# Fourier layers of a vision tower: mode products in twelve short runs, later last transposes, and a bank of its own for the fourth inverse fill

### Which function is being tuned?

```python
h = layer_norm(x @ fc0_w + fc0_b, ln0_g, ln0_b)
for i in range(4):                                  # h is (image, channel, 64, 64)
    x_ft = rfft2(h)                                 # 12 x 12 low modes at either end of the first axis
    out_ft[:, :, :12, :12] = einsum('bixy,ioxy->boxy', x_ft[:, :, :12, :12], w1[i])
    out_ft[:, :, -12:, :12] = einsum('bixy,ioxy->boxy', x_ft[:, :, -12:, :12], w2[i])
    x1 = irfft2(out_ft, s=(64, 64))
    x2 = einsum('bchw,oc->bohw', h, conv_w[i]) + conv_b[i]
    h = layer_norm(x1 + x2, ln_g[i], ln_b[i])       # over the channels
    if i < 3: h = gelu(h)
h = gelu(h @ fc1_w + fc1_b); h = gelu(h @ fc2_w + fc2_b)
h = (h @ fc3_w + fc3_b)[..., 0]                     # then the transformer
```

### What does the change do?

The mode products of a slot, which ran as six halves of a fill (two at the end of step 7, then two each in steps 0 and 1 of the next slot), run as twelve quarters of a fill from step 7 to step 2, at four places in a step, two of which are new: between `convolve` and `conv_modes`, and ahead of `add_var`. The last two transposes (f = 3) leave step 7 and are issued in step 0 of the next slot, behind its first scale load. The fourth inverse fill goes to bank 7 rather than bank 3, is issued with the third in step (6, 1), and ScalarE and VectorE take it as their first work of step 7. Bank 7 had held the second half's variance sums, which now share bank 6 with the first half's, so the sums of each half wait for the read of the half before.

```diff
--- before.py
+++ after.py
@@ -207,7 +207,8 @@
 
     logit_ps, bias_ps = bank[5], bank[7]
 
-    var_ps = [bank[6][:, 0:VARS], bank[7][:, 0:VARS]]
+    var_ps = bank[6][:, 0:VARS]
+    half_ps = (bank[2], bank[3], bank[2], bank[7])
 
     names = ("first_in norm_in late_in early_step fc0_ready late_step fold_w centered vary_done vary_act vary_dve spec_stored "
              "mixed_loaded tok_stored x_loaded x_high x_split "
@@ -258,6 +259,12 @@
 
         return 0 <= g < FORWARD
 
+    def takes(g, t):
+        return (TAKE_INVERSE_AT if g <= FORWARD else LAST_TAKE_AT).get(t, ()) if has_inverse(g + 2) else ()
+
+    def first_takes(g, t):
+        return TAKE_INVERSE_FIRST_AT.get(t, ()) if g <= FORWARD and has_inverse(g + 2) else ()
+
     def inverses(g, t, late):
         return (INVERSE_AT if g <= FORWARD else LAST_INVERSE_AT).get((t, late), ()) if has_inverse(g + 2) else ()
 
@@ -275,14 +282,18 @@
         return dev[:, n * CHUNK:(n + 1) * CHUNK]
 
 
-    TURN_AT = {4: 0, 5: 1, 6: 2, 7: 3}
-
-    MIX_AT = {(0, 0): ((1, 0),), (0, 1): ((1, 1),), (1, 0): ((2, 0),), (1, 1): ((2, 1),)}
-    FIRST_MIX_AT = NCH - 1
+    TURN_AT = {4: 0, 5: 1, 6: 2}
+
+    MIX_PARTS = (range(0, 4), range(4, 7), range(7, 10), range(10, KX))
+    MIX_AT = {(7, 1): ((0, 0),), (7, 3): ((0, 1),), (8, 0): ((0, 2),), (8, 1): ((0, 3),),
+              (8, 2): ((1, 0),), (8, 3): ((1, 1),), (9, 0): ((1, 2),), (9, 1): ((1, 3),),
+              (9, 2): ((2, 0),), (9, 3): ((2, 1),), (10, 0): ((2, 2),), (10, 1): ((2, 3),)}
     FORWARD_Y_AT = {(1, 1): 0, (2, 0): 1, (2, 1): 2, (3, 0): 3}
     FORWARD_W_AT = 4
     VARY_AT = {5: 0, 6: 1}
-    INVERSE_AT = {(5, 1): (0,), (6, 0): (1,), (6, 1): (2,), (7, 0): (3,)}
+    INVERSE_AT = {(5, 1): (0,), (6, 0): (1,), (6, 1): (2, 3)}
+    TAKE_INVERSE_AT, LAST_TAKE_AT = {5: (0,), 6: (1, 2)}, {6: (0, 1, 2, 3)}
+    TAKE_INVERSE_FIRST_AT = {7: (3,)}
     LAST_INVERSE_AT = {(6, 0): (0, 1), (6, 1): (2, 3)}
     MIX_BANKS = ((0, 2), (1,))
 
@@ -413,6 +424,8 @@
             for t in range(NCH):
                 if 0 <= NCH * g + t + AHEAD < NCH * SLOTS:
                     load_scale(NCH * g + t + AHEAD)
+                if t == 0 and has_forward(g - 1):
+                    turn(g - 1, T_FILLS - 1)
                 if t in STORE_AT:
                     of, half = (g, 1) if STORE_AT[t] == 0 else (g + 1, 0)
                     if 0 <= of < SLOTS:
@@ -454,12 +467,12 @@
                     pe.wait_ge(s["mix_low"], len(MIX_BANKS) * FORWARD)
 
                     pe.wait_ge(s["fc2_act"], FC2_BEFORE)
-            if f >= 2:
-
-                pe.wait_ge(s["inv_half"], D_FILLS * gd + f - 1)
+            if f == 2:
+
+                pe.wait_ge(s["inv_half"], D_FILLS * gd + 1)
             mv = mixed[:].bitcast(F16).rearrange("p (o m e) -> p e o m", e=2, o=8)
             for j in range(2):
-                mm = product(inv_ps[f % 2][0:SK * QI, j * 256:(j + 1) * 256],
+                mm = product(half_ps[f][0:SK * QI, j * 256:(j + 1) * 256],
                              lambda e: mv[:, e, 2 * f + j, :],
                              lambda e: inv_w[:, e * 256:(e + 1) * 256])
             mm.then_inc(s["inv_half_ps"], 1)
@@ -471,13 +484,13 @@
                 pe.wait_ge(s["norm_in"], n_loads["norm_in"])
 
             half, n = divmod(t, HALF_NCH)
-            if n == 0 and g > 0:
-                pe.wait_ge(s["var_read"], 2 * g + half - 1)
+            if n == 0 and 2 * g + half > 0:
+                pe.wait_ge(s["var_read"], 2 * g + half)
             for x in range(2):
                 row = x * VAR_ROWS + n * WQ
                 for j in range(4):
                     c = (t % SQ) * CHUNK + j * 2 * VARS + x * VARS
-                    mm = nc.tensor.matmul(var_ps[half][CH * j:CH * (j + 1), :],
+                    mm = nc.tensor.matmul(var_ps[CH * j:CH * (j + 1), :],
                                           mean_sel[:, CH - WQ - row:2 * CH - WQ - row], squares[:, c:c + VARS],
                                           start=(n == 0 and x == 0), stop=(n == HALF_NCH - 1 and x == 1))
             mm.then_inc(s["var_added"], 1)
@@ -562,26 +575,23 @@
                 nc.tensor.matmul(turn_ps[b][:, 0:HALF * QI], t[:], spec_v[:, h * HALF:(h + 1) * HALF, :],
                                  start=True, stop=True).then_inc(s["vary_done"], 1)
 
-        def mix(g, n, half):
+        def mix(g, n, part):
 
             layer, f = g // nq, MIX_ORDER[n]
-            if (n, half) == (0, 0):
+            if (n, part) == (0, 0):
                 pe.wait_ge(s["vary_act"], 2 * (g + 1))
                 pe.wait_ge(s["vary_dve"], 2 * (g + 1))
                 pe.wait_ge(s["centered"], 4 * (layer + 1))
                 if has_inverse(g + 3):
 
                     pe.wait_ge(s["inv_half"], D_FILLS * (g + 3 - nq + 1) - 1)
-            if (n, half) == (1, 0) and has_inverse(g + 3):
-
-                pe.wait_ge(s["inv_half"], D_FILLS * (g + 3 - nq + 1))
-            for k in (range(0, 7), range(7, KX))[half]:
+            for k in MIX_PARTS[part]:
                 for j in range(4):
                     m = (4 * f + j) * KX + k
                     mm = nc.tensor.matmul(mix_out(f)[32 * j:32 * j + 32, k * NV * QI:(k + 1) * NV * QI],
                                           mix_w[layer % 2][:, m * CH:(m + 1) * CH],
                                           variants[:, m * NV * QI:(m + 1) * NV * QI], start=True, stop=True)
-            if half == 1:
+            if part == len(MIX_PARTS) - 1:
                 mm.then_inc(s["mix_done"], 1)
 
         def head(i, pairs):
@@ -660,9 +670,6 @@
 
         def spectral(g, t, late):
 
-            if has_forward(g - 2) and not has_last_modes(g - 2):
-                for n, half in MIX_AT.get((t, late), ()):
-                    mix(g - 2, n, half)
             if has_forward(g - 1):
                 if (t, late) in FORWARD_Y_AT:
                     forward_y(g - 1, FORWARD_Y_AT[t, late])
@@ -672,21 +679,29 @@
                     vary(g - 1, VARY_AT[t])
             for f in inverses(g, t, late):
                 inverse_w(g + 2, f)
-            if (t, late) == (FIRST_MIX_AT, 1) and has_forward(g - 1) and not has_last_modes(g - 1):
-                for half in range(2):
-                    mix(g - 1, 0, half)
+        def mixes(g, t, place):
+
+            for of, at in ((g - 1, t), (g - 2, t + NCH)):
+                if has_forward(of) and not has_last_modes(of):
+                    for n, part in MIX_AT.get((at, place), ()):
+                        mix(of, n, part)
 
         for g in range(-1, SLOTS):
             following = g + 1 < SLOTS
             for t in range(NCH):
                 if following:
                     convolve(g + 1, t)
+                mixes(g, t, 0)
+                if following:
                     conv_modes(g + 1, t)
+                mixes(g, t, 1)
                 if t > 0 and following:
                     add_var(g + 1, t - 1)
                 if t == 0 and g >= 0:
                     add_var(g, NCH - 1)
+                mixes(g, t, 2)
                 spectral(g, t, 0)
+                mixes(g, t, 3)
                 spectral(g, t, 1)
                 if g > FORWARD:
                     if t == 0 and g > FORWARD + 1:
@@ -694,8 +709,8 @@
                     head(g - FORWARD - 1, pairs_at(t))
             if has_forward(g - 1) and has_last_modes(g - 1):
                 for n in range(MIX_FILLS):
-                    mix(g - 1, n, 0)
-                    mix(g - 1, n, 1)
+                    for part in range(len(MIX_PARTS)):
+                        mix(g - 1, n, part)
         turn_tokens(nq - 2)
         head(nq - 1, range(HEAD_SLOTS))
         turn_tokens(nq - 1)
@@ -707,7 +722,7 @@
 
                 act.wait_ge(s["conv_done"], 8 * (g - 1))
             act.wait_ge(s["inv_half_ps"], D_FILLS * (g - nq) + f + 1)
-            act.activation(half_view(g, 0, f), inv_ps[f % 2][0:SK * QI, :].rearrange(
+            act.activation(half_view(g, 0, f), half_ps[f][0:SK * QI, :].rearrange(
                 "p (e x j) -> p e x j", e=2, x=WQ * 4), ACT.Copy).then_inc(s["inv_half_high"], 1)
 
         def square(g, t):
@@ -803,6 +818,8 @@
         for g in range(-1, SLOTS):
             following = g + 1 < SLOTS
             for t in range(NCH):
+                for f in first_takes(g, t):
+                    half_high(g + 2, f)
                 if g >= 0:
                     gelu_high(g, t)
                 if following:
@@ -824,9 +841,8 @@
                         take_spectra(g - 1, 1)
                     if t in VARY_AT:
                         take_variants(g - 1, VARY_AT[t])
-                for late in range(2):
-                    for f in inverses(g, t, late):
-                        half_high(g + 2, f)
+                for f in takes(g, t):
+                    half_high(g + 2, f)
                 if g > FORWARD:
                     head(g - FORWARD - 1, pairs_at(t))
             if has_forward(g - 1) and has_last_modes(g - 1):
@@ -846,7 +862,7 @@
```

(11 more changed lines are left out.)

### What did one profiled run look like?

How to read it: one execution, slowest core, us unless ns; L and a number is a source line. 1 busy time by engine, 2 the same in 40 slices (tenths; PEclk the granted TensorE clock), 3 DMA queues, 4 the chain that set the end, 5 groups by cost and what they waited for, 6 DMA issues and landing times.

```text
span 1183.2 us, 31065 instructions; the slowest of 8 cores (1174.3 to 1183.2 us)
## 1 busy us (share of the span) xinstructions
PE 917.2 (78%) x12953; PEld 592.3 (50%) x12953; DVE 575.4 (49%) x1083; ACT 637.5 (54%) x1118; POOL 496.0 (42%) x737
## 2 busy tenths in 40 slices
PE   5347897887888788888898888888894692975837
PEld 2124565675667566766676663332121352444724
DVE  4345554654556465556654652233103467446357
ACT  2245665664666566556665668788982521532220
POOL 3984367643568543687343532233200610320010
PEclk9556688996989899989888988999986555555558
DMA  6368787668776778876667744544422000000000
GB/s 159 81 122 133 169 155 153 129 119 177 126 172 125 129 142 161 183 147 125 135 121 145 127 119 123 126 105 114 125 49 63 7 1 1 1 1 1 1 0 10
DMA packets 216320, 120.67 MB, mean 102 GB/s; under 512 B 183586, under 2 KB 184914, under 8 KB 216180
## 3 DMA queue, kind: packets, MB, share of 16 engines
q1 hardware_dynamic: 216180, 118.68, 48.7%
HBM read 61.60 MB, written 10.89 MB: 61 GB/s over the span
## 4 chain that ended last, share of the span: by engine, by line
PE 37%; DVE 17%; ACT 17%; issue 9%; POOL 7%; SPq 6%; DMA 6%; ACTq 0%; DVEq 0%; POOLq 0%
PE bank L203 15%; ACT dev L729 4%; SPq L371 4%; ACT rows L786 4%; DVE dev L880 3%; PE bank L619 2%; POOL hidden L1099 2%; DMA scale<-rstd_dram 2%; ACT squares L718 2%; PE bank L1314 2%; DVE half_inv L862 2%; PE bank L581 2%; PE bank L606 2%; PE bank L480 2%; ACT half_inv L710 1%
## 5 line engine op out<-in xcount | busy, mean ns | idle before, releaser
L1099 POOL TENSOR_TENSOR hidden<-dev,hidden 128x512 f16<-128x512 f32 x160 | 189.8, 1186 | 359.0 <-ACT hidden L733 359.0
L729 ACT ACTIVATE dev<-dev,shift,gain 128x512 f32<-128x512 f32 x160 | 130.5, 816 | 220.5 <-DVE dev L880 220.5
L872 DVE TENSOR_SCALAR dev<-bank,bias 128x512 f32<-128x512 f32 x160 | 119.6, 748 | 158.7 <-PE bank L203 158.1
L880 DVE TENSOR_TENSOR dev<-dev,scale 128x512 f32<-128x512 f32 x160 | 129.1, 808 | 125.1 <-DMA scale<-rstd_dram 124.4
L718 ACT ACTIVATE squares<-dev 128x512 f32<-128x512 f32 x160 | 99.4, 621 | 76.4 <-DVE dev L872 75.8
L203 PE MATMUL bank<-inv_y,half_inv 104*128 104x256 f16 x768 | 120.4, 299 | 23.2 <-DVE half_inv L862 23.2
L203 PE MATMUL bank<-fwd_y,rows 128*128 128x52 f16 x1536 | 108.1, 230 | 34.0 <-DVE spec_y L884 20.1
L203 PEld LDWEIGHTS bank<-inv_y,half_inv 104*128 104x128 f16 x768 | 98.7, 149 | 65.9 <-DVE half_inv L862 30.4
L203 PE MATMUL bank<-hidden,conv_w 128*128 128x512 f16 x384 | 120.3, 427 | 1.1 <-issue 1.1
L203 PEld LDWEIGHTS bank<-fwd_y,rows 128*128 128x128 f16 x1536 | 100.8, 167 | 40.8 <-DVE spec_y L884 21.8
L480 PE MATMUL bank<-squares,mean_sel 128*32 128x64 f32 x2560 | 79.3, 249 | 40.0 <-ACT squares L718 37.1
(11 more groups left out here) (264 smaller groups left out, 1545.8 us busy)
## 6 DMA issues: line engine op xcount, KB each, us to landing
scale<-rstd_dram SPq DMA_DIRECT2D x160, 256.0 KB, 3.9
mix_w<-in_mix_w SPq DMA_DIRECT2D x16, 624.0 KB, 6.2
mix_w<-hidden SPq DMA_DIRECT2D x132, 64.0 KB, 2.0
rstd_dram<-rstd SPq DMA_DIRECT2D x160, 32.0 KB
spec_dram<-stage SPq DMA_DIRECT2D x32, 156.0 KB, 3.6
mixed<-spec_dram SPq DMA_DIRECT2D x16, 312.0 KB, 3.3
variants<-hidden SPq DMA_DIRECT2D x60, 64.0 KB, 2.0
rows<-hidden SPq DMA_TRANSPOSE x128
```

Source lines behind the costliest of these rows:

```text
L729: act.activation(chunk, chunk, ACT.Gelu if 1 <= P < LAYERS else ACT.Identity, bias=shift[:, P:P + 1], scale=gain[:, P:P + 1]).then_inc(s[" ...
L872: dve.tensor_scalar(dev_chunk(g, t), conv_bank(g, t)[:], 1 / W_SCALE, bias[:, P:P + 1], ALU.mult, ALU.add).then_inc(s["dev_ready"], 1)
L880: dve.tensor_tensor(d, d, scale[n % SCALES][:], ALU.mult).then_inc(s["normed"], 1)
L1099: pool.tensor_tensor(state[:, QCOLS + t * CHUNK:QCOLS + (t + 1) * CHUNK], dev_chunk(g, t), state[:, t * CHUNK:(t + 1) * CHUNK], ALU.subtra ...
```

### How long did it take before?

| What | Value |
|---|---|
| median of 3 runs | 1187.51 us |
| profiled execution, its time | 1185.07 us |
| profiled execution, its span (slowest core) | 1183.2 us |
| TensorE busy | 917.2 us (78%) |
| ScalarE, VectorE, GpSimd busy | 637.5, 575.4, 496.0 us |
| chain of waits by engine | TensorE 37%, VectorE 17%, ScalarE 17%, issue 9%, GpSimd 7%, SyncE's queue 6%, DMA 6% |
| transposes' issue (L371) in that chain | 4% |
| mode products (L581), matmul | 61.0 us busy, 4992 records |
| TensorE busy in the slot from 551 to 591 us | 34.21 of 40 us, granted clock 0.87 |

### What did the forecast say?

TensorE, busy about 34 of some 40 us per slot, was taken as the tightest engine. Gains of 1.0, 0.5 and 0.4 us sum to 1.9 us in about 12 slots, near 22 us: 1166 us, range 1144 to 1186.

### Did it help?

Change in run time: +1.8%.

The changed kernel takes 1207.22 us (median of 4 runs, 1202.88 to 1211.34) against 1187.24 us for the kernel before beside it. The ratio is 1.0175, with a 95% interval of 1.0116 to 1.0233. The profiled execution's slowest core has a span of 1202.1 us.

A forecast was written before the change was run, and what follows sets the result against it.

The forecast's parts named there:

- the inverse part: Fourth inverse fill with its own bank and earlier take: 2.8 us per slot of waits nearly go, 1.0 us kept.
- the move of the transposes: Last transposes behind the third chunk's scale load: its scaling no longer waits 2.34 us; only some 0.4 us counts.
- strongest way to the other side: Row transforms wait 1.5 to 2.5 us per slot for later transposes; slots lose 0.8 us more each; 1200 us.
- waits of 1.12 and 1.68 us per slot: At a slot's end, the fourth inverse fill and next inverse convolution start late; both waits should nearly go.
- the wait for the third fill's take: First product run, now ahead of the variance sums, must wait for this take; gives back about 1 us.
- this delay, at 0.7 us: The fourth inverse fill's earlier take delays the slot's eighth chunk by 0.7 us.
- The shorter product runs: Between longer matmuls, instruction supply should keep up: half of 15.5 us idle inside mode products, 0.5 us per slot.
- The single bank for the variance sums: Variance sums in one bank should wait for nothing, as the read comes well ahead of the next sums.

### Why was the prediction wrong?

**The main cause of the measured outcome is the late place of the last two transposes.** With these alone moved back to step 7, and the product runs and the inverse part as changed, the kernel took 1183.8 us, 0.9991 of the kernel before, against 1207.22 us and 1.0175 for the whole change. With these alone moved in the kernel before, it took 1199.74 us, a ratio of 1.0131. Two effects make the place costly: the rows land later and hold up the row transforms, and the transposes' issue and traffic cost time in the late place even where nobody waits for their rows (told below, with the product runs). The row transforms need the last transposes' rows. Take as marker VectorE's first read of variance sums in a slot; the early half of a slot is from there to the next such read, the late half is the rest. Behind the scale load the transposes' issue ended 3.67 us after the marker rather than 2.82 us, and the first row transform started at 7.10 us rather than 6.11 us. The first effect sets the time of the changed kernel: with 48 product matmuls per slot left out, the transform still started at 6.99 us, the wait for rows was 64.6 us in 14 slots, and the ratio was 1.0208. In the kernel before with only the transposes moved, the transform also started 1.07 us later (6.09 us instead of 5.02), but TensorE's wait for rows was only 0.26 us per slot, and its idle time without a shown releaser grew from 1.75 to 2.25 us; how the two effects share that loss stays open.

**The prediction took the move of the transposes for a gain of 0.4 us per slot; this is the step that failed, in its sign.** The runs showed a loss in its place: late against early transposes, with the rest of the change in both, made the slot's early half 1.64 us longer. The prediction read two things rightly: the transposes occupied the issuing queue for 2.97 us ahead of a scale load, and a scaling waited 2.34 us for that load. The scaling's wait went: the third chunk's scaling started 4.61 us behind the marker and not at 5.85 us. It also said that TensorE was still on products and row transforms then. But those row transforms are what waits for the transposes. The scaling behind the load had slack: with the transposes moved back it started at 7.37 us, and the kernel was 1.84 points faster than the changed one (a point is 1% of the time before). The row transform had almost none: it followed the end of the transposes' issue by 3.8 us before the change and by 3.4 us after it, and 3.4 us is also what it took with the 48 product matmuls left out, where every row transform waited for rows. The prediction had that wait as its strongest way to the other side, with row transforms waiting 1.5 to 2.5 us per slot (1.21 us was measured in the early half) and 1200 us, and gave a loss of over 1% a chance of 0.07. The kernel before showed 5.0 us of this wait in three slots on its slowest core, and 0.8 to 1.8 us on the other seven. Such a small sum was read as distance; it was a path about to become the longest.

**The inverse part was kept at 1.0 us per slot, of which the runs show nothing in the time.** The mechanism was right: the waits of 1.12 and 1.68 us per slot went, 36.8 us became 1.3 us, and the wait for the third fill's take gave back 1.3 us per slot where about 1 us was forecast (18.2 us in 14 slots). With this part alone the slot's late half fell from 18.47 to 17.25 us, but the early half grew from 20.95 to 22.13 us, and the ratio was 0.9979 (0.9949 to 1.0010). The mis-sized step is the assumption that a slot's halves add up. The late half ended earlier, the last transposes did not come earlier with it, and the row transforms began 6.16 us behind the marker instead of 5.02 us. The traces show what kept the transposes back (slots 5 to 14; with this part alone, cores 4 to 7). Counted from the variance read that starts the late half, the slot's eighth chunk was scaled at 13.27 us instead of 12.73, GpSimd finished its low half at 16.79 us instead of 16.15, and the transposes, which need it, were issued at 16.98 us instead of 16.64. The forecast had this delay, at 0.7 us, and did not follow it to the transposes.

**The shorter product runs were to halve a stall of 15.5 us; the stall doubled to 31.6 us.** With inverse part and early transposes, six halves of a fill gave a ratio of 0.9979 and twelve quarters 0.9991, the same within their intervals, and the early half had 2.46 and 1.77 us of such stalls. So short runs shorten the stalls a little, and no time comes of it. From 150 to 830 us, in the mean of eight cores, the stalls in front of products were 14.5 us before, 34.3 us with the inverse part alone, 25.8 us with the short runs added, and 31.5 us with the late transposes as well. In the changed kernel they end 1.46 us (median of 148; 1.3 to 1.6 us for eight in ten) after the transfer of a 16 KB instruction block ended, and so they are read as TensorE out of instructions. So the inverse part more than doubled them; that blocks used to arrive in the waits that it removed is argued, not tested. The late transposes lengthened them. With nobody waiting for the last transposes' rows (part of the computation is left out by that), moving them from step 7 to the late place still took the ratio from 0.9936 to 1.0036, the stalls in the early half from 2.05 to 2.78 us, and the first instruction block behind the marker from 2.78 to 3.66 us. That the transposes hold the blocks up is the likely way and is not shown by itself. The stalls do not add to the wait for rows while the rows come last, since with the stalls almost gone (1.6 us) the time stayed at 1208.05 us.

**The loss is larger than the idle time.** Late transposes against early ones, with the rest of the change in both, lengthened the early half by 1.64 us. Only 0.73 us of this is TensorE idle (4.37 against 3.64 us). The other 0.92 us is TensorE busy for longer with the same work (19.26 against 18.34 us), as the time at the lower clock rose from 6.7 to 9.6 us of an early half. Behind the pause the row transforms and convolutions meet the lower clock. On the slowest core TensorE was busy for 2.11 of the 4 us from 566 us on, and the granted clock, 1.00 there, was 0.57 in the next 4 us (in the first two rows below the clock stands behind the busy times of TensorE's matmuls and weight loads, VectorE, ScalarE and GpSimd). Three convolution matmuls took 1.46 us at 577.52 us, where the clock was 1.2 GHz, and 0.81 us at 582.10 us. The means of slots 5 to 14 of all cores go the same way: between 3.5 and 7.5 us behind the marker TensorE was idle for 1.02 us in the kernel before, 1.70 us in the changed kernel with its transposes back, 2.57 us in the changed one and 3.40 us in that with fewer products, and from 7 to 11 us the clock was at its lower level for 0.32, 0.58, 0.87 and 0.98 of the time. That the pause brings the clock down is read from this order; no run changes the one without the other.

```profile
566.00:570.00 4.00, 2.11 (x32) 1.89 (x32) 0.21 (x1) 2.32 (x4) 3.42 (x9) 1.00 0.45 105
570.00:574.00 4.00, 4.00 (x81) 2.52 (x80) 0.75 (x1) 0.50 (x1) 1.33 (x2) 0.57 0.16 35
```

```profile
577.52 1.46 PE L203 MATMUL bank<-hidden,conv_w 128*128 128x512 f16 x3
...
582.10 0.81 PE L203 MATMUL bank<-hidden,conv_w 128*128 128x512 f16 x3
```

**What held.** The single bank for the variance sums cost nothing that shows: no wait of TensorE for their read appears from 150 to 830 us, and with the inverse part alone the ratio was 0.9979.

### What carries over to other kernels?

When two transfers share an issuing queue, ask of each which engine waits for it and with how much slack, before one is put ahead of the other; a wait of a few us in three slots of sixteen can be a path with almost no slack, and should not be left out of the sum. Measure a slot by the work that everything follows (here the row transforms behind the last transposes) and not by the wait that was removed: 1.2 us taken out ahead of that point came back whole behind it. And where TensorE runs hundreds of tiny matmuls, look at its instruction blocks beside its matmuls: here idle time without a shown releaser ended at a nearly fixed time behind a block, and it moved about instead of going away.

### What did the runs show of the hardware?

TensorE's instructions came in blocks of 16 KB over a DMA queue of their own, 103 of them with 1.69 MB in the changed kernel as before, and 91 where, from the second slot on, 192 records of TensorE (matmuls and weight loads) per slot were left out. From 150 to 700 us of the changed kernel the view of the DMA queues (queue and kind: packets, MB, share of 16 engines) reads:

```profile
q1 hardware_dynamic: 156415, 74.86, 70.8%
q8 instruction: 73, 1.20, 1.0%
```

Around a slot's edge, where the products run, these blocks followed each other by some 4.6 us (median, slots 5 to 14 of all cores), although one took only 1.1 us to transfer, and the stalls of 0.8 to 2.9 us ended 1.3 to 1.6 us behind a block. With late transposes the first block behind the marker came 3.55 us after it, with early ones, in the kernel with the rest of the change, 2.95 us. The Trainium skill, "Runtime: NRT & Kernel Launch", section "Instruction fetch mechanics", states blocks of 16 KiB or 256 instructions, fetched over a queue of the sequencer's own while the engine goes on, mostly hidden. The size and the queue agree with this trace. In front of these products the fetch was not hidden, if the 31.6 us of such stalls are rightly put down to it.

The other surprise is that a short pause goes with a larger loss: of the 1.64 us per slot that the late place costs, 0.92 us is TensorE busy for longer with the same work, with 2.9 us more of the early half at 1.2 GHz (9.6 against 6.7 us).
